# Pipeline one step shorter in a small attention, and the last sums moved from GpSimd to VectorE

## The chip, the cores and the metric

The kernel runs on one NeuronCore of one Trainium2 chip. The metric is device time in microseconds (us) of one launch; lower is better. PE is TensorE, ACT is ScalarE, DVE is VectorE, POOL is GpSimd, SP is SyncE, which here only issues DMAs. Each engine works through its own list of instructions in order, and the lists meet only at semaphores.

## The reference

The model is one transformer layer on x of 2 batches x 1024 tokens x 256 features, all in fp32.

```python
x = x + attn(cond_attention(x, bias, mask, ...), ...)   # two attentions in a row
x = x + ffn(moe(x, ...), w_router, w_block)             # mixture of experts, then a top-k block

# moe: softmax router over 8 experts, the best 2 per token, plus a shared expert; result y
# ffn, with x := y, per batch of L = 1024 tokens:
k = int(L * 0.75)
scores = einsum('bld,d->bl', x, w_router)
_, top_idx = top_k(scores, k)
selected = take_along_axis(x, top_idx[:, :, None], axis=1)
processed = gelu(einsum('bkd,de->bke', selected, w_block))
out = x.at[batch_idx, top_idx].set(processed)
```

So a token whose score is in the top three quarters gets gelu(y @ w_block), and the others keep y. With the residual, the last result is Z = X1 + gelu(y W) for a chosen token and Z = X1 + y for the rest.

The second attention (`attn`) has 8 heads with 4 features for query and key, leaky scores, and a softmax. This path of the kernel treats only the four row tiles that differ (two per batch); all others are alike and are held by one "null" row of 8 heads.

## The kernel before

Tokens lie in tiles of 128 on the partitions: NT = 16 tiles, TB = 8 per batch, and chunks c of 4 tiles (NC_ = 4 chunks). The kernel is a row of stages, each with a barrier behind it: the first attention (to about 125 us), the second one (`mix_few`, up to 191 us), and one long stage for the mixture of experts and the top-k block.

**The second attention, `mix_few`** (lines 553 to 1025). It has NSP = 8 steps, s = 0 to 7; a step is one batch, and two of the heads (x = 0, 1), each with 256 keys and two query tiles. The work of a step goes through the engines thus:

- PE `scores(s)`, L704, into one of three banks (`psS[(2s + x) % 3]`); it waits until `ttr` has read x = 0 of step s - 1
- ACT `relu(s)`, L797, into RA
- DVE `ttr(s)`, L930: the minimum of two forms of the score, which is the leaky score, and its row extreme, four instructions
- ACT the exponential, L811, four instructions
- PE transposes T(s), L739; DVE copies them out, PT, L1005
- PE the product with V, PV(s), L768, then, after each second step, ACT copies it (OTs, L836), PE turns it back (L777) and DVE scales it (`outputs`, L962), which lets POOL add it to the residual (L866)

PE issues in iteration s: `scores(s+2)`, T(s), PV(s-1). ACT issues in iteration s: the exponentials of s, then `relu(s+2)`, then the null row's or the OTs copy. DVE issues in iteration s: `ttr(s+2)`, the null row's work (L982 in s = 0, L1009 and L1012 in s = 3), the PT copies of s, then `weights` or `outputs`. POOL closes the stage: `null_part` (L857, L863, L866) four times and `early_part` (L871) twice, six additions each, in the order null 0, null 1, early 0, null 2, early 1, null 3.

**The end of the last stage.** Results of the experts come back from DRAM by four 1 MB loads into YR (L2328), two buffers; the load of chunk 2 waits for the sums of chunk 0, and that of chunk 3 for those of chunk 1. Then:

- DVE sums Y += weight x YR, L2749, eight instructions a chunk
- PE `result_turned(c)` (L2535) turns the chunk, ACT copies it to FT (L2618), PE `scores(c)` (L2543), ACT copies to SR (L2620), PE `own_scores(c)` (L2550) turns a row of scores into a column. Order on PE: turned(0), then for each c: scores(c), turned(c+1), own_scores(c)
- PE `through_block(c)`, L2558: four tiles of y @ w_block, each released by ACT's GELU (L2624) two tiles earlier. `masks_counted(b)`, L2574: 28 small matmuls that count, for each token, the larger scores. Order on PE: through_block(0), masks_counted(0), through_block(1), (2), (3), masks_counted(1)
- DVE `compare(b)`: for each of 8 tiles one comparison with the scores of the batch (L2762) and one of equal scores (L2765). `compare(1)` waits after its copy of SC for masks_counted(0), since it reuses GT. Then `choose(b)` (L2773 to L2777) gives sel, and `finish(b)` (L2783) writes Z
- POOL adds Z = X1 + Y (L2393) tile by tile as Y gets ready, and then GE = GE - Y (L2396) tile by tile as each GELU gets ready
- SP stores Z by chunks (L2332)

DVE's order is Y sums, compare(0), compare(1), choose(0), finish(0), choose(1), finish(1). It is written out by hand, as is every other queue here.

Of the kernel before, what the change touches and what calls it, by code (L numbers as in the profile page):

```python
# [8 lines left out]
ALU = mybir.AluOpType  # L9
# [3 lines left out]
P = 128  # L13
B, N, D = 2, 1024, 256
TB = N // P
NT = B * TB
KD = D // P
CH = 512
NC_ = B * N // CH
# [66 lines left out]
def program(nc, x, bias1, cond, mask, g_in, null_bias, wq1, wkv1, wo1, g_out, wq2T, bq2, wk2T, bk2, wv2T,  # L86
            bv2, gamma, wtT, wgT, w_gate, w_up, w_down, sw_gate, sw_up, sw_down, w_router, w_block, out):
    top = ExitStack()
    with top:
# [463 lines left out]
        def mix_few():  # L553
# [8 lines left out]
            with ExitStack() as st:  # L562
# [219 lines left out]
                def _(act):  # L782
# [18 lines left out]
                    relu(1)  # L801
                    for s in range(NSP + 1):
                        if s < NSP:
                            b, hh, js = step(s)
                            for x, j in enumerate(js):
                                h = 4 * hh + j
                                U = UU[s % 2][x]
                                for q in range(2):
                                    i = 2 * b + q
                                    act.wait_ge(ttr_done, 4 * s + 2 * x + q + 1)  # L810
                                    act.activation(U[:, q * KQ:(q + 1) * KQ], U[:, q * KQ:(q + 1) * KQ], ACT.Exp,  # L811
                                                   scale=-1.0, bias=nm[:, i, h:h + 1], accum_out=rs[:, i, h:h + 1]
                                                   ).then_inc(exp_done, 1)
# [4 lines left out]
                        if s + 2 < NSP:  # L818
                            relu(s + 2)
# [63 lines left out]
                def _(dve):  # L883
# [84 lines left out]
                    ttr(1)  # L968
                    for s in range(NSP + 2):
                        if s + 2 < NSP:  # L970
                            ttr(s + 2)
# [1181 lines left out]
        with ExitStack() as s3:  # L2153
# [6 lines left out]
            with ExitStack() as st:  # L2160
# [58 lines left out]
                sel = tensor(st, "sel", [P, NT])  # L2219
                GE = X  # L2220
# [19 lines left out]
                pool_done = sem(st, "pool_done")  # L2240
# [31 lines left out]

                SPACED = 2 * NT - 1
# [62 lines left out]
                def _(pool):  # L2336
# [20 lines left out]
                    def spaced(n):  # L2357

                        pool.memset(pause[:, :], 0.0).then_inc(pool_done, 1)  # L2359
                        pool.wait_ge(pool_done, n + 1)  # L2360
# [29 lines left out]

                    for t in range(NT):
                        pool.wait_ge(s_y, 2 * TT * (t // TT) + TT + t % TT + 1)
                        pool.tensor_tensor(Z[:, t, :], X1[:, t, :], Y[:, t, :], ALU.add).then_inc(pool_done, 1)  # L2393
                    for t in range(NT):
                        pool.wait_ge(s_ge, t + 1)
                        pool.tensor_tensor(GE[:, t, :], GE[:, t, :], Y[:, t, :], ALU.subtract).then_inc(pool_done, 1)  # L2396

                @blk.tensor
                def _(pe):
# [128 lines left out]
                    def result_turned(c):  # L2528
# [8 lines left out]

                    def scores(c):
# [24 lines left out]
                    result_turned(0)  # L2563
                    for c in range(NC_):
                        scores(c)
                        if c + 1 < NC_:
                            result_turned(c + 1)
                        own_scores(c)
# [9 lines left out]
                    through_block(0)  # L2578
                    masks_counted(0)
                    for c in range(1, NC_):  # L2580
                        through_block(c)
                    masks_counted(1)
# [44 lines left out]
                def _(dve):  # L2627
# [141 lines left out]
                    def choose(b):  # L2769
# [6 lines left out]
                                                psG[b][:, 1:TB], ALU.subtract), True)  # L2776
                        chain(dve.tensor_tensor(sel[:, ts], rank[:, ts], need[:, :], ALU.is_lt), True)  # L2777

                    def finish(b):
                        dve.wait_ge(pool_done, SPACED + b * TB + TB)  # L2780
                        for t in range(b * TB, b * TB + TB):
                            dve.wait_ge(pool_done, SPACED + NT + t + 1)
                            dve.scalar_tensor_tensor(out=Z[:, t, :], in0=GE[:, t, :], scalar=sel[:, t:t + 1],  # L2783
# [40 lines left out]
```

## Time and profile before

| | us |
|---|---|
| median of 3 runs | 391.59 (391.46 to 392.07) |
| the profiled execution | 392.07 |
| its span | 390.3 |
| PE busy | 308.1 (79%) |
| DVE busy | 205.9 (53%) |
| POOL busy | 182.2 (47%) |
| ACT busy | 135.7 (35%) |

The shares are averages over stages with different bounds. The profiled execution's time is 1.8 us more than its span, which begins with the first instruction and ends with the last. The granted clock of PE was 0.895 of full speed on average over the span.

### The profile page before, as it was taken

The numbers are of one execution on the slowest core, as the hardware profiler recorded it, in microseconds if no ns is written. First come the engines' busy times: TensorE is split into PE (matmuls) and PEld (weight loads), VectorE is DVE, ScalarE is ACT, GpSimd is POOL, SyncE is SP. The second block draws the span as 40 slices with busy tenths as digits, with TensorE's granted clock in tenths as the row PEclk, the third lists the DMA queues.
The fourth block names the chain that finished last, engine by engine and source line by source line (L and its number), as shares of the span: only waits on it lengthen the run. The fifth ranks groups of instructions, "written<-read, shape, count | busy, mean of one in ns | idle before, by whom it ended". The sixth has DMA issues, their size and how long they took to land.

```text
span 390.3 us, 5777 instructions
## 1 busy us (share of the span) xinstructions
PE 308.1 (79%) x1625; PEld 210.9 (54%) x1625; DVE 205.9 (53%) x730; ACT 135.7 (35%) x428; POOL 182.2 (47%) x306
## 2 busy tenths in 40 slices
PE   0399999988998977996384799919999998058890
PEld 0246766646765744543342456517888886035680
DVE  0724554531732445687157455514555554099996
ACT  0246677663011167562120000003555555014440
POOL 1308998862020000128701878751666666166380
PEclk9999999999999675599698599988999999559996
DMA  4879930000029500000100222224555541542006
GB/s 127 252 188 292 301 98 3 2 0 3 0 85 317 126 0 0 3 0 0 29 1 0 94 93 85 91 86 138 159 158 163 152 129 54 180 149 103 0 2 216
DMA packets 36185, 37.84 MB, mean 97 GB/s; under 512 B 5422, under 2 KB 31791, under 8 KB 36146
## 3 DMA queue, kind: packets, MB, share of 16 engines
q1 hardware_dynamic: 31762, 28.90, 25.4%
q0 software_dynamic: 3408, 8.41, 6.2%
q8 instruction: 17, 0.28, 0.3%
q10 hardware_dynamic: 976, 0.08, 0.2%
q14 instruction: 22, 0.18, 0.2%
HBM read 21.74 MB, written 16.55 MB: 98 GB/s over the span
## 4 chain that ended last, share of the span: by engine, by line
PE 23%; POOL 10%; DVE 9%; DMA 4%; issue 3%; ACT 1%; DVEq 0%; POOLq 0%; SPq 0%
PE psU L2490 9%; PE psY L2508 4%; POOL XS L2370 4%; POOL XS L2379 4%; DVE Y L2749 3%; DMA YR<-YS 3%; PE psG L2480 2%; POOL pause L2359 2%; DVE WGU L2783 2%; DVE GT L2762 2%; PE psY L2500 1%; PE psU L2558 1%; PE psG L2414 1%; PE psU L2414 1%; DVE eqj L2765 1%
## 5 line engine op out<-in xcount | busy, mean ns | idle before, releaser
L2387 POOL DMA_INDIRECT YS<-YB,IB x39 | 38.4, 984 | 35.0 <-issue 23.2
L2490 PE MATMUL psU<-WGU,XT 128*128 x156 | 41.2, 388 | 0.1
L2600 ACT COPY XT<-psG 128x256 f32<-128x256 f32 x39 | 14.7, 378 | 64.0 <-PE psG L2480 64.0
L1196 POOL TENSOR_SCALAR UU<-UU,rs 128x257 f32<-128x257 f32 x32 | 29.8, 931 | 0.0
L1361 ACT ACTIVATE UU<-UU,nm 128x129 f32<-128x129 f32 x64 | 28.4, 452 | 0.7 <-DVE nm L1470 0.7
L2490 PEld LDWEIGHTS psU<-WGU,XT 128*128 128x128 f32 x156 | 27.2, 194 | 2.7 <-issue 0.5
L1470 DVE CUSTOM_DVE_ANT_0 UU<-psS,BI 128x129 f32<-128x129 f32 x64 | 19.1, 355 | 16.7 <-PE psS L1249 16.7
L1195 POOL TENSOR_SCALAR UU<-UU,rs 128x129 f32<-128x129 f32 x32 | 19.6, 612 | 16.0 <-DVE rs L1480 15.8
L2370 POOL DMA_INDIRECT XS<-AI,SI x16 | 15.7, 981 | 23.8 <-DVE SI L2689 19.7
L857 POOL TENSOR_TENSOR T<-Vn,wn 128x128 f32<-128x128 f32 x8 | 3.0, 398 | 48.0 <-DVE wn L953 48.0
L2733 DVE TENSOR_SCALAR LK<-psU 128x128 f32<-128x128 f32 x39 | 11.3, 291 | 25.7 <-PE psU L2490 25.6
L2749 DVE SCALAR_TENSOR_TENSOR Y<-YR,W,Y 128x256 f32<-128x256 f32 x32 | 18.3, 643 | 12.2 <-DMA YR<-YS 12.2
L2508 PE MATMUL psY<-WD,HT 128*128 x78 | 23.4, 382 | 0.0
L2425 PE MATMUL psY<-SD,HH 128*128 128x256 f32 x64 | 17.1, 415 | 7.9 <-DVE HH L2715 7.9
L930 DVE CUSTOM_DVE_ANT_0 UU<-psS,RA,NL 128x256 f32<-128x256 f32 x32 | 13.7, 480 | 16.2 <-ACT RA L797 13.7
L2480 PE MATMUL psG<-ident,XB 128*128 128x128 f32 x78 | 15.3, 282 | 8.7 <-DMA XB<-XS 8.7
L2425 PEld LDWEIGHTS psY<-SD,HH 128*128 128x128 f32 x64 | 13.1, 207 | 12.8 <-issue 10.3
L1488 DVE COPY PT<-psTt 128x384 f32<-128x384 f32 x16 | 8.9, 555 | 20.3 <-PE psTt L1320 20.3
L2393 POOL TENSOR_TENSOR WGU<-AI,Y 128x256 f32<-128x256 f32 x16 | 12.9, 835 | 14.3 <-DVE Y L2749 14.3
L2480 PEld LDWEIGHTS psG<-ident,XB 128*128 128x128 f32 x78 | 11.2, 146 | 13.0 <-issue 9.3
L2607 ACT COPY HT<-psY 128x128 f32<-128x128 f32 x39 | 10.3, 265 | 21.6 <-PE psY L2500 21.6
L2379 POOL DMA_INDIRECT XS<-AI,SI x16 | 15.5, 969 | 4.4 <-POOL pause L2359 4.4
(313 smaller groups left out, 733.9 us busy)
## 6 DMA issues: line engine op xcount, KB each, us to landing
XS<-PZ SPq DMA_DIRECT2D x1, 5011.5 KB, 20.1
XB<-XS SPq DMA_DIRECT2D x39, 128.5 KB, 2.1
YR<-YS SPq DMA_DIRECT2D x4, 1024.0 KB, 5.4
BI<-in_bias SPq DMA_DIRECT2D x4, 512.0 KB, 8.0
out_dram<-WGU SPq DMA_DIRECT2D x4, 512.0 KB, 3.0
X<-in_x SPq DMA_DIRECT2D x2, 768.0 KB, 10.3
BI<-in_bias SPq DMA_DIRECT2D x4, 256.0 KB, 7.5
Wo<-in_wo SPq DMA_DIRECT2D x1, 1024.0 KB, 7.4
```

The costliest lines, as they stand in the source:

```text
L1195: pool.tensor_scalar(U[:, he, 0:W1], U[:, he, 0:W1], rs[:, d, 2 * he:2 * he + 1], None, ALU.mult)
L1196: pool.tensor_scalar(U[:, he, W1:WU], U[:, he, W1:WU], rs[:, d, 2 * he + 1:2 * he + 2], None, ALU.mult).then_inc(n_done, 1)
L1361: act.activation(U[:, he, cols], U[:, he, cols], ACT.Exp, scale=-1.0, bias=nm[:, d, n:n + 1], accum_out=rs[:, d, n:n + 1]).then_inc(exp_do ...
L1470: dve.tensor_tensor_reduce(out=U[:, he, cols], in0=psS[2 * (d % 2) + he][:, cols], in1=BI[:, h, cols], scale=-1.0, scalar=-NEG, op0=ALU.ad ...
L2370: pool.indirect_dma_start(XS[:, :], bass.IndirectOffsetOnAxis(ap=SI[:, 0, t:t + 1], axis=0), AI[:, t, :], None).then_inc(s_g0[t // TB], 16)
L2379: pool.indirect_dma_start(XS[:, :], bass.IndirectOffsetOnAxis(ap=SI[:, 1, t:t + 1], axis=0), AI[:, t, :], None).then_inc(s_g1, 16)
L2387: pool.indirect_dma_start(YS[:, :], bass.IndirectOffsetOnAxis(ap=IB[:, b, n:n + 1], axis=0), YB[i][:, n, :], None, bounds_check=2 * NTOK - ...
L2425: mm = pe.matmul(psY[c % 2][:, t, :], HH[n % 2][:, t * P:(t + 1) * P], SD[:, m, :], start=m == 0 and t % 2 == 0, stop=m == NS_ - 1, skip_g ...
L2480: mm = pe.transpose(psG[b % 2][:, (k * SUB + n) * P:(k * SUB + n + 1) * P], XB[b % RING][:, n, k * P:(k + 1) * P], ident[:, :])
L2490: mm = pe.matmul(psU[b % 2][:, n * D:(n + 1) * D], XT[b % 2][:, k, n * P:(n + 1) * P], WGU[:, k, bass.ds(which[b], 1), :].rearrange("p a m ...
L2508: mm = pe.matmul(result(b)[:, n * D:(n + 1) * D], HT[b % 2][:, n * P:(n + 1) * P], WD[:, bass.ds(which[b], 1), :].rearrange("p a d -> p (a ...
L2749: dve.scalar_tensor_tensor(out=Y[:, t, :], in0=YR[c % 2][:, t % TT, k, :], scalar=W2[:, k, t:t + 1], in1=Y[:, t, :], op0=ALU.mult, op1=ALU ...
```

## The change

Four things are changed together.

1. In `mix_few`, ACT's relu and DVE's ttr run one step ahead instead of two, and both now stand at the head of an iteration. PE's order is as before.
2. POOL's 32 additions at the end are gone. DVE's `finish` instead makes two passes over the eight tiles of a batch: Z = GE x sel + X1, then a wait for these, then Z = Y x nsel + Z. A new small instruction gives nsel, the opposite of sel.
3. On PE, the turning of chunk c stands directly ahead of its scores, and own_scores(c) behind scores(c+1).
4. On PE, through_block(0) and (1) stand ahead of masks_counted(0).

The semaphore `pool_done` is replaced by `s_space` for POOL's pauses alone.

```diff
@@ ACT, mix_few
                     relu(0)
-                    relu(1)
                     for s in range(NSP + 1):
+                        if s + 1 < NSP:
+                            relu(s + 1)
...
-                        if s + 2 < NSP:
-                            relu(s + 2)
@@ DVE, mix_few
-                    ttr(1)
                     for s in range(NSP + 2):
-                        if s + 2 < NSP:
-                            ttr(s + 2)
+                        if s + 1 < NSP:
+                            ttr(s + 1)
@@ POOL, last stage
-                    for t in range(NT):
-                        pool.wait_ge(s_y, 2 * TT * (t // TT) + TT + t % TT + 1)
-                        pool.tensor_tensor(Z[:, t, :], X1[:, t, :], Y[:, t, :], ALU.add).then_inc(pool_done, 1)
-                    for t in range(NT):
-                        pool.wait_ge(s_ge, t + 1)
-                        pool.tensor_tensor(GE[:, t, :], GE[:, t, :], Y[:, t, :], ALU.subtract).then_inc(pool_done, 1)
@@ PE, last stage
-                    result_turned(0)
-                    for c in range(NC_):
-                        scores(c)
-                        if c + 1 < NC_:
-                            result_turned(c + 1)
-                        own_scores(c)
+                    for c in range(NC_ + 1):
+                        if c < NC_:
+                            scores(c)
+                        if c >= 1:
+                            own_scores(c - 1)
...
-                    through_block(0)
-                    masks_counted(0)
-                    for c in range(1, NC_):
-                        through_block(c)
-                    masks_counted(1)
+                    for b in range(B):
+                        for c in range(NC_ // B):
+                            through_block(NC_ // B * b + c)
+                        masks_counted(b)
@@ DVE, last stage
+                        chain(dve.tensor_tensor(nsel[:, ts], rank[:, ts], need[:, :], ALU.is_ge))
                         chain(dve.tensor_tensor(sel[:, ts], rank[:, ts], need[:, :], ALU.is_lt), True)
 
                     def finish(b):
-                        dve.wait_ge(pool_done, SPACED + b * TB + TB)
                         for t in range(b * TB, b * TB + TB):
-                            dve.wait_ge(pool_done, SPACED + NT + t + 1)
-                            dve.scalar_tensor_tensor(out=Z[:, t, :], in0=GE[:, t, :], scalar=sel[:, t:t + 1],
+                            dve.wait_ge(s_ge, t + 1)
+                            chain(dve.scalar_tensor_tensor(out=Z[:, t, :], in0=GE[:, t, :], scalar=sel[:, t:t + 1],
+                                                           in1=X1[:, t, :], op0=ALU.mult, op1=ALU.add))
+                        after()
+                        for t in range(b * TB, b * TB + TB):
+                            dve.scalar_tensor_tensor(out=Z[:, t, :], in0=Y[:, t, :], scalar=nsel[:, t:t + 1],
                                                      in1=Z[:, t, :], op0=ALU.mult, op1=ALU.add).then_inc(s_z, 1)
```

In the new order PE's `scores(c)` begins with the lines of the old `result_turned(c)`.

## Rows read from the trace of the kernel before

**Rows 1.** Chain that ended last, from the last sums on: start, us, what.
```profile
359.73 0.67 PE psG L2535 x4
...
369.06 1.29 DVE GT L2762 x2
```

**Rows 2.** Timeline of DVE, last stage: start, us, line, operation, tiles [idle before].
```profile
340.64 9.05 DVE L2749 SCALAR_TENSOR_TENSOR Y<-YR,W,Y 128x256 f32<-128x256 f32 x16 [11.49 <-DMA YR<-YS]
...
359.60 0.15 DVE L2756 COPY SC<-psY 128x8 f32<-128x8 f32 x1
...
365.54 0.35 DVE L2765 SCALAR_TENSOR_TENSOR eqj<-SR,SC,low 128x128 f32<-128x128 f32 x1
...
378.30 0.17 DVE L2773 TENSOR_REDUCE rank<-cnt 128x8 f32<-128x16 f32 x1
...
378.96 4.20 DVE L2783 SCALAR_TENSOR_TENSOR WGU<-X,sel,WGU 128x256 f32<-128x256 f32 x8
...
383.67 3.25 DVE L2783 SCALAR_TENSOR_TENSOR WGU<-X,sel,WGU 128x256 f32<-128x256 f32 x8
```

**Rows 3.** L2765 alone in compare(0), compare(1): stretch, length, busy (instructions), clock.
```profile
359.60:368.70 9.10, 3.61 (x16) 1.00 0.00 0
369.00:378.25 9.25, 3.79 (x16) 1.00 0.01 2
```

**Rows 4.** Costliest groups of the page, the sums: busy, mean ns | idle before.
```profile
L2749 DVE SCALAR_TENSOR_TENSOR Y<-YR,W,Y 128x256 f32<-128x256 f32 x32 | 18.3, 643 | 12.2 <-DMA YR<-YS 12.2
```

**Rows 5.** Timeline of PE, last stage.
```profile
344.97 1.94 PE L2535 MATMUL psG<-ident,Y 128*128 128x128 f32 x8 [14.34 <-DVE Y L2749]
...
353.59 1.98 PE L2543 MATMUL psY<-FT,wr_m 128*128 128x512 f32 x4 [0.33 <-ACT FT L2618]
355.41 1.04 PE L2535 MATMUL psG<-ident,Y 128*128 128x128 f32 x8
356.38 0.40 PE L2550 MATMUL psY<-ident,SR 1*128 1x1 f32 x4
357.23 1.98 PE L2543 MATMUL psY<-FT,wr_m 128*128 128x512 f32 x4 [0.45 <-ACT FT L2618]
...
368.10 0.84 PE L2574 MATMUL psG<-one_b,GT 128*128 128x1 bf16 x28
368.80 10.61 PE L2558 MATMUL psU<-WB,FT 128*128 128x256 f32 x48
```

**Rows 6.** Timeline of POOL, second attention.
```profile
177.45 0.72 POOL L866 TENSOR_TENSOR AI<-T 128x256 f32<-128x256 f32 x1 [3.10 <-DVE T L962]
...
190.29 0.72 POOL L866 TENSOR_TENSOR AI<-T 128x256 f32<-128x256 f32 x1
```

**Rows 7.** Timeline of PE, second attention.
```profile
145.08 2.07 PE L704 MATMUL psS<-KE,QE 4*128 4x256 f32 x8 [0.29 <-DVE nm L930]
149.15 2.10 PE L739 MATMUL psTt<-ident,UU 128*128 128x128 f32 x8 [1.99 <-ACT UU L811]
...
157.46 1.92 PE L768 MATMUL psO<-PT,V 128*32 128x256 f32 x8
159.31 2.08 PE L704 MATMUL psS<-KE,QE 4*128 4x256 f32 x8
...
171.68 0.66 PE L739 MATMUL psTt<-ident,UU 128*128 128x128 f32 x4 [0.40 <-ACT UU L811]
```

**Rows 8.** Timeline of ACT, second attention.
```profile
147.44 0.49 ACT L825 ACTIVATE UU<-UU,nm 8x256 f32<-8x256 f32 x1
...
159.43 0.37 ACT L836 COPY OTs<-psO 128x256 f32<-128x256 f32 x1 [1.68 <-PE psO L768]
```

**Rows 9.** L930 over the stage: duration in ns, min/median/max, first and last start.
```profile
L930 DVE CUSTOM_DVE_ANT_0 UU<-psS,RA,NL x32: 475/480/484, 130.1 to 174.4; 128x256 f32<-128x256 f32 x32
```

**Rows 10.** PE alone where its clock rises: stretch, length, busy (instructions), clock.
```profile
164.00:165.00 1.00, 1.00 (x4) 0.56 0.00 0
165.00:166.00 1.00, 1.00 (x11) 1.00 0.00 0
```

More of the change, by code:

```diff
@@ L2219, in program @@
                 sel = tensor(st, "sel", [P, NT])
+                nsel = tensor(st, "nsel", [P, NT])
                 GE = X
@@ L2239, in program @@
                 s_i1 = sem(st, "s_i1")
-                pool_done = sem(st, "pool_done")
+                s_space = sem(st, "s_space")
                 s_g1 = sem(st, "s_g1")
@@ L2271, in program @@
                 blk = st.enter_context(nc.Block())
-                SPACED = 2 * NT - 1
                 def bank(c, k):
@@ L2357, in spaced @@
                     def spaced(n):
-                        pool.memset(pause[:, :], 0.0).then_inc(pool_done, 1)
-                        pool.wait_ge(pool_done, n + 1)
+                        pool.memset(pause[:, :], 0.0).then_inc(s_space, 1)
+                        pool.wait_ge(s_space, n + 1)
                     home = AI[:, :, D:D + 1].bitcast(I32)
@@ L2526, in _, with scores @@
                     pe.wait_ge(s_wr, 2)
-                    def result_turned(c):
+                    def scores(c):
                         pe.wait_ge(s_y, 2 * TT * (c + 1))
@@ L2536, in result_turned @@
                             mm.then_inc(s_yt, 1)
-                    def scores(c):
                         pe.wait_ge(s_ft, KD * (c + 1))
```

## The prediction, made before the changed kernel ran

> **What bounds the kernel now.** I read the chain of waits from its end, then each engine's timeline around the two places that the change touches. From 359.6 us to the end the chain goes through PE once, from the last turned chunk at 359.73 to the counts, and stays on DVE from 369.06 on [rows 1]. DVE's two compares, two chooses and two finishes follow each other with almost no idle time [rows 2]. The one stop is ahead of compare(1)'s first comparison, at 369.06, where it waits for PE's counts, which began at 368.10 [rows 1, 5]. DVE's last instruction ends at 386.92, and 3.4 us for the last store follow. So here every added DVE instruction counts in full, and so does every us by which PE's counts come later than DVE needs them.
>
> The second attention ends with POOL: from its wait for DVE's `outputs` of group 1, which ended at 177.45, it works on almost without a stop until 191.01 [rows 6]. That DVE result comes out of PE's chain of steps. Up to 165 us PE ran at 1.2 GHz (granted clock 0.50) and from there on at 2.4 GHz [rows 10]. In the slow part it is busy without a gap from 149.15 on, so PE's own work sets the pace there and the look-ahead of two steps hides ACT and DVE [rows 7]. What moves the end of group 1's steps moves the stage; what comes later has cover by POOL's 13.6 us.
>
> **Second attention, one step less of look-ahead.** No work is added; what changes is who waits. PE still asks for scores(s+2) at the head of iteration s, and these need x = 0 of ttr(s+1), two instructions at 0.41 us apart, 0.8 in all (each lasts 0.48 and they overlap) [rows 9]. Before, ttr(s+1) was done an iteration earlier. Now it is at the head of DVE's iteration s, and its relu at the head of ACT's iteration s. I replay the queues with the durations of the rows.
>
> (a) scores(3) began at 145.08 [rows 7]. Now relu(2) stands behind the null row's exponentials on ACT, which ended at 147.9 [rows 8], and which themselves come 1.8 us earlier because relu(2) and ttr(2), 1.0 and 1.6 us, no longer stand ahead of the null row's relu and sums. So relu(2) starts at 146.2, ttr(2) at 146.7, and scores(3) at about 147.7, 2.6 later. But T(1) had waited 1.99 us for its exponentials anyway [rows 7]; they are ready at 148.7 or so and it now follows scores(3) at 149.8. Net 0.7.
>
> (b) scores(4) loses nothing: PE has 4 us of T(1) and PV(0) while DVE does PT(1) and ttr(3).
>
> (c) scores(5) began at 159.31, right behind PV(1), which ended at 159.38 [rows 7]. Now it needs ttr(4), that needs relu(4), and this stands behind the OTs copy, which waits for PV(1) itself. The path from PV(1)'s end to scores(5) is OTs 0.3 [rows 8], relu 0.5, ttr 0.8 and 0.07 for each of three hand-overs: 1.8 us.
>
> (d) scores(6) needs ttr(5), behind DVE's `outputs` of group 0, which waits for PE's turn-back: 0.07 + 0.4 + 0.8 + 0.07 = 1.35.
>
> (e) scores(7) is like (c), 1.8, but T(5)'s waits for the exponentials, 0.40 [rows 7] and about as much again for its second half, vanish: 1.1.
>
> Sum 0.7 + 1.8 + 1.35 + 1.1 = 4.95 us on the `outputs` of group 1. PE's clock matters here. It rose in the trace while PE did the null row's product in iteration 3 [rows 10]. If it rises at the same piece of work, the whole sum counts; if at the same time of day, some 2.5 us of work that was slow before falls into the fast part and halves, which gives back up to 2. From the same replay with a rise 0.9 us behind that piece I get 4.6, and 2.5 with an unmoved rise. I take 4.7. Bounds: below 0.5 (clock fast throughout, where the waits (c) to (e) fall on time that PE has), above 7 (a rise one iteration later). The two later groups are 4 to 5 us ahead of POOL's need, so they stay hidden.
>
> On the clock: the row says that PE was busy without a gap from 149.15 to 164.9 and still ran at 1.2 GHz [rows 7, 10]. The Trainium skill ("TensorE: Matmul & The Clock Gate", What's actually happening) says that the throttled state is the default and activity releases it. By that the three new gaps would work against the rise, and could keep the slow clock to the end of the stage; this is rival 2.
>
> **End of the last stage.** (f) Y sums. The 16 instructions of the first two chunks took 9.05 us, 0.57 each, while POOL added; eight finish instructions without POOL took 3.25, 0.406 each [rows 2]. Without POOL all 32 go at 0.406: chunk 0's sums end 0.9 earlier, chunk 1's 2.5 earlier, and with the loads that wait for them (5.4 us each by the page) the last chunk's end moves from 359.6 to about 356. This gain is not usable, because compare(0) also waits for own_scores(1), which is now behind scores(2). PE's chain, which began at 344.97, starts 0.9 earlier: scores(1) at 352.7 instead of 353.59, and so to 354.7, own_scores(0) 0.4, turned(2) 1.0 up to 356.1, 0.8 for ACT's copies, scores(2) 1.98 up to 358.9, own_scores(1) 0.4 [rows 5]: 359.3, and DVE starts at 359.4 instead of 359.60 [rows 2]. Gain 0.2.
>
> (g) compare(0) took 9.1. Its L2765 was busy 3.61 us; eight uncollided pairs of instruction and read-out are 8 x 0.36 = 2.9 (one lasts 0.35, its read-out ends 0.01 later) [rows 2, 3], so 0.7 was POOL's doing. Now 8.4: it ends at 367.8.
>
> (h) The wait. turned(3) follows at 359.3 instead of 359.73 [rows 1], and what is behind it on PE, scores(3) and through_block, 0.4 earlier as well. But eight tiles instead of four now stand ahead of the counts. A tile costs 10.61 / 12 = 0.88 us [rows 5], so the counts begin at 368.10 - 0.4 + 3.5 = 371.2, and DVE at 0.96 behind that, as before, at 372.2. Before 369.06: +3.1. DVE idles for about 4 us.
>
> (i) compare(1) and the gap behind it took 9.24 up to 378.30; less the excess 3.79 - 2.9 = 0.9 it is 8.35 and choose(0) starts at 380.5, +2.2.
>
> (j) finish. choose(0) 0.66 plus 0.15 for nsel; 16 instructions instead of 8 at 0.406 = 6.5 and 0.1 for the wait between the passes (before 4.12 from 378.96 to 383.08, of which 0.87 was POOL's): ends at 387.9. choose(1) with nsel 0.75, finish(1) 6.6 (before 3.25): 395.2. Against 386.92 this is +8.3. The last store follows as before. The GELUs end near 380, well ahead of use; masks_counted(1) needs the last comparison and has 7 us of cover.
>
> **Sum.** 4.7 + 8.3 = 13.0 us on the profiled execution's 392.07 gives 405.1. That execution was 0.5 above the median of the three runs, so 404.6.
>
> **Rivals.**
> 1. The look-ahead is cheap: PE's clock rises early or unmoved and the new waits cost 0.5 to 2.5. For it: POOL has a long tail and ACT and DVE are far from full. Against it: (c) and (d) are waits for PE's own last result, which nothing covers. 391.6 + 8.3 + 1.5 = 401.4. Chance 0.17.
> 2. The slow clock stays to the end of the stage. PE's work from 165 to the turn-back of group 1 at 175.7 was about 9 us at the fast clock and would double: 5 + 9, and 1 for group 3 that then shows behind POOL, 15 us. 391.6 + 8.3 + 15 = 415. For it, PE did not get up through 15 busy us before; against it, the same null product comes again. Chance 0.08.
> 3. The wait (h) is smaller, because PE's chain comes earlier with DVE's sums (clock up sooner in the last stage, own_scores(1) not the gate): at best all of the 3.6 us of (f) reach compare(0) and through_block. 404.6 - 3.4 = 401.2. Chance 0.1.
> 4. Other side: DVE's bare work sets the end. POOL's collisions cost it 18.3 - 32 x 0.406 = 5.3 in the sums [rows 4], 1.6 in the compares and 0.9 in finish(0), 7.8 in all; added are 16 x 0.406 + 0.5 = 7.0. If PE is never waited for and the look-ahead is free, the time is 391.6 - 0.8 = 390.8. It decides only if the counts of batch 0 are there when compare(0) ends, and they have eight tiles ahead of them. Chance 0.02.
> 5. Nothing measurable happens (gains and losses cancel between rivals 1, 3 and 4). 391.6. Chance 0.02.
>
> **How the numbers follow.** The forecast has 0.61 and its own range is 402 to 407. The range of 8 in 10 takes in rivals 1 and 3 in part: 400.5 to 409. About 0.2%, 0.8 us, is what a measurement of this kernel can tell from no change. Slower by more than that 0.96, within it 0.02, faster 0.02.
>
> **What would show it.** In the trace after: `outputs` of group 1 near 182 instead of 177; gaps of PE ahead of L704 near 160, 168 and 173 of 1.3 to 1.8 us, put down to DVE; POOL's last L866 near 195.7. In the last stage, DVE idle for 3 to 4 us ahead of compare(1)'s first L2762; the finish instructions 32 at 0.41, with no L2765 above 0.36. It would be wrong if own_scores(1) is not what releases compare(0), if PE's clock rises at another piece of work, or if the stage's end is not on POOL's queue behind group 1.

## The result, and the profile after

The changed kernel is slower: median 405.17 us of four runs (403.06 to 409.50) against 391.83 us; ratio 1.032, 95% interval 1.025 to 1.040. The forecast was 404.6 us in 400.5 to 409. The profiled execution took 403.21 us with a span of 401.5, against 392.07 and 390.3. The ratios with an interval, here and below, compare only executions in the fast state, while the medians are of all, and in the job of e5, e8, e10 and e13, where four fast executions of the kernel before took 387.0 to 388.7 us, these ratios come out higher than the quotients of the medians.

Two lengths cut that difference up, and are used for every run below. **A** is the second attention, from PE's first `scores(0)` to POOL's last addition to the residual (PE's first instructions of `mix_few` are earlier, at 113.4 us before and 114.5 after). **T** is the last stage's end, from DVE's first sum of YR to DVE's last instruction. Before they were A = 127.26 to 191.01 = 63.75 us [rows 6] and T = 340.64 to 386.92 = 46.28 us [rows 2]. After, A = 128.41 to 194.07 = 65.7 and T = 344.72 to 398.07 = 53.35. So the last stage gave 7.1 of the 11.2 us of span, and the second attention 1.9. The rest is 1.15 ahead of the second attention and 1.0 between the two, in code that the change doesn't touch; over the runs below the start of A varied from 126.3 to 128.5 and the stretch between A and T from 149.6 to 151.2.

PE in the second attention of the changed kernel (timeline: start and duration in us, line, operation, tiles, and in brackets the idle time before and its releaser), which answers to [rows 7]:

```profile
147.39 2.08 PE L704 MATMUL psS<-KE,QE 4*128 4x256 f32 x8 [3.09 <-DVE nm L929]
149.39 1.97 PE L739 MATMUL psTt<-ident,UU 128*128 128x128 f32 x8
...
158.69 1.13 PE L704 MATMUL psS<-KE,QE 4*128 4x256 f32 x8 [1.90 <-DVE nm L929]
...
167.17 1.13 PE L704 MATMUL psS<-KE,QE 4*128 4x256 f32 x8 [1.63 <-DVE nm L929]
...
172.22 1.13 PE L704 MATMUL psS<-KE,QE 4*128 4x256 f32 x8 [1.90 <-DVE nm L929]
```

The four gaps of the prediction are there, put down to DVE's ttr: 3.09 instead of 0.29 us ahead of scores(3), then 1.90, 1.63 and 1.90 ahead of scores(5), (6) and (7). POOL's waits for DVE's `outputs` of groups 1 and 2, and its last addition (timeline of POOL), which answer to [rows 6]:

```profile
179.85 0.73 POOL L865 TENSOR_TENSOR AI<-T 128x256 f32<-128x256 f32 x1 [7.21 <-DVE T L961]
...
186.94 0.73 POOL L865 TENSOR_TENSOR AI<-T 128x256 f32<-128x256 f32 x1 [0.59 <-DVE T L961]
...
193.35 0.72 POOL L865 TENSOR_TENSOR AI<-T 128x256 f32<-128x256 f32 x1
```

Counted from scores(0), group 1 is 1.25 us later than before (51.44 against 50.19 us), and what POOL does behind it takes 0.7 more (14.2 against 13.6), because it now waits 0.59 us for group 2. Before, the same addition had no wait, as DVE had been done 1.0 us earlier, at 182.87 (timelines of DVE and POOL):

```profile
182.38 0.49 DVE L962 TENSOR_TENSOR T<-psO,rg 128x128 f32<-128x128 f32 x2 [0.67 <-PE psO L777]
...
183.88 0.74 POOL L866 TENSOR_TENSOR AI<-T 128x256 f32<-128x256 f32 x1
```

The end of the last stage, DVE and then PE (timelines), which answer to [rows 2] and [rows 5]:

```profile
344.72 6.43 DVE L2735 SCALAR_TENSOR_TENSOR Y<-YR,W,Y 128x256 f32<-128x256 f32 x16 [11.36 <-DMA YR<-YS]
353.20 6.42 DVE L2735 SCALAR_TENSOR_TENSOR Y<-YR,W,Y 128x256 f32<-128x256 f32 x16 [2.05 <-DMA YR<-YS]
362.78 0.17 DVE L2742 COPY SC<-psY 128x8 f32<-128x8 f32 x1 [3.16 <-PE psY L2538]
...
371.04 0.16 DVE L2742 COPY SC<-psY 128x8 f32<-128x8 f32 x1
375.46 1.28 DVE L2748 TENSOR_SCALAR_CACHE_REDUCE GT<-SR,SC 128x1024 bf16<-128x1024 f32 x1 [4.26 <-PE psG L2561]
...
383.70 0.17 DVE L2759 TENSOR_REDUCE rank<-cnt 128x8 f32<-128x16 f32 x1
...
384.38 3.26 DVE L2769 SCALAR_TENSOR_TENSOR WGU<-X,sel,AI 128x256 f32<-128x256 f32 x8
387.68 3.26 DVE L2773 SCALAR_TENSOR_TENSOR WGU<-Y,nsel,WGU 128x256 f32<-128x256 f32 x8
```

```profile
358.61 1.09 PE L2525 MATMUL psG<-ident,Y 128*128 128x128 f32 x8
360.42 1.98 PE L2531 MATMUL psY<-FT,wr_m 128*128 128x512 f32 x4 [0.73 <-ACT FT L2604]
362.34 0.40 PE L2538 MATMUL psY<-ident,SR 1*128 1x1 f32 x4
...
367.48 7.17 PE L2546 MATMUL psU<-WB,FT 128*128 128x256 f32 x32
374.49 0.84 PE L2561 MATMUL psG<-one_b,GT 128*128 128x1 bf16 x28
```

DVE's sums without POOL beside them take 6.43 us for 16 (0.40 each, before 9.05), and end at 359.62, 14.9 us after the first instead of 19. DVE then waits 3.16 us for own_scores(1), which stands behind scores(2) at 362.34, and later 4.26 us for the counts, which stand behind eight tiles. The two finishes are now four passes of eight instructions at 3.26 us a pass.

### The profile page after: what moved, and what is told of

Read it like the earlier page. It is cut to its first block, busy times and chain, and to the rows that moved or that the text cites. A ratio compares the mean times of both kernels' runs of the same rounds, so it can differ in the third digit from the quotient of the medians.

```text
span 401.5 us, 5763 instructions
## 1 busy us (share of the span) xinstructions
PE 306.8 (76%) x1625; PEld 209.7 (52%) x1625; DVE 206.0 (51%) x748; ACT 135.8 (34%) x428; POOL 157.3 (39%) x274
## 4 chain that ended last, share of the span: by engine, by line
PE 25%; POOL 10%; DVE 7%; issue 4%; DMA 3%; ACT 1%; POOLq 0%; DVEq 0%; SPq 0%
PE psU L2480 8%; POOL XS L2367 4%; PE psY L2498 4%; POOL XS L2376 4%; PE psY L2531 2%; PE psG L2470 2%; PE psU L2546 2%; POOL pause L2356 2%; DVE WGU L2769 2%; DVE GT L2748 1%; DVE WGU L2773 1%; DMA YR<-YS 1%; PE psY L2490 1%; PE psG L2525 1%; ACT FT L2604 1%
## 5 line engine op out<-in xcount | busy, mean ns | idle before, releaser
L2480 PE MATMUL psU<-WGU,XT 128*128 x156 | 42.1, 394 | 0.1
L1359 ACT ACTIVATE UU<-UU,nm 128x129 f32<-128x129 f32 x64 | 28.4, 452 | 0.7 <-DVE nm L1468 0.7
L1468 DVE CUSTOM_DVE_ANT_0 UU<-psS,BI 128x129 f32<-128x129 f32 x64 | 19.1, 356 | 17.8 <-PE psS L1247 17.8
L856 POOL TENSOR_TENSOR T<-Vn,wn 128x128 f32<-128x128 f32 x8 | 3.0, 401 | 43.9 <-DVE wn L952 43.8
L2415 PEld LDWEIGHTS psY<-SD,HH 128*128 128x128 f32 x64 | 13.1, 207 | 12.8 <-issue 10.3
L2735 DVE SCALAR_TENSOR_TENSOR Y<-YR,W,Y 128x256 f32<-128x256 f32 x32 | 12.9, 481 | 13.4 <-DMA YR<-YS 13.4
L704 PE MATMUL psS<-KE,QE 4*128 4x256 f32 x64 | 11.1, 471 | 10.2 <-DVE nm L929 10.2
L2376 POOL DMA_INDIRECT XS<-AI,SI x16 | 15.6, 972 | 4.4 <-issue 3.1
L2599 ACT COPY YB<-psY 128x256 f32<-128x256 f32 x39 | 14.5, 372 | 6.7 <-PE psY L2498 5.8
## 6 DMA issues: line engine op xcount, KB each, us to landing
XB<-XS SPq DMA_DIRECT2D x39, 128.5 KB
```

What stands on the lines that cost most here:

```text
L1359: act.activation(U[:, he, cols], U[:, he, cols], ACT.Exp, scale=-1.0, bias=nm[:, d, n:n + 1], accum_out=rs[:, d, n:n + 1]).then_inc(exp_do ...
L1468: dve.tensor_tensor_reduce(out=U[:, he, cols], in0=psS[2 * (d % 2) + he][:, cols], in1=BI[:, h, cols], scale=-1.0, scalar=-NEG, op0=ALU.ad ...
L2376: pool.indirect_dma_start(XS[:, :], bass.IndirectOffsetOnAxis(ap=SI[:, 1, t:t + 1], axis=0), AI[:, t, :], None).then_inc(s_g1, 16)
L2415: mm = pe.matmul(psY[c % 2][:, t, :], HH[n % 2][:, t * P:(t + 1) * P], SD[:, m, :], start=m == 0 and t % 2 == 0, stop=m == NS_ - 1, skip_g ...
L2480: mm = pe.matmul(psU[b % 2][:, n * D:(n + 1) * D], XT[b % 2][:, k, n * P:(n + 1) * P], WGU[:, k, bass.ds(which[b], 1), :].rearrange("p a m ...
```

## The experiments

Each kernel is the kernel before with the edit shown. In the table the time is the median, set against the median of the kernel before in the same job (391.98 for e1 to e4, 392.66 for e5, e8, e10 and e13, 391.83 for e6, e9, e12 and e14); A and T are from its profile, in us.

| run | edit | time | against before | A | T |
|---|---|---|---|---|---|
| before | | | | 63.75 | 46.28 |
| e1_ahead | part 1 | 401.28 | +9.3 | 73.1 | 46.1 |
| e2_adds | part 2 | 395.20 | +3.2 | 61.9 | 49.1 |
| e3_turn | part 3 | 391.95 | 0.0 | 61.8 | 46.05 |
| e4_counts | part 4 | 394.43 | +2.4 | 63.7 | 48.4 |
| e10_adds_turn | parts 2, 3 | 396.41 | +3.8 | 63.5 | 50.4 |
| e5_tail | parts 2, 3, 4 | 399.85 | +7.2 | 63.9 | 53.9 |
| e8_defer | POOL's additions after the sums | 391.40 | -1.3 | 63.4 | 45.2 |
| e13_defer_early | the same, counts behind 2 tiles | 391.56 | -1.1 | 57.9 | 43.9 |
| e6_dve1 | part 1 on DVE only | 398.19 | +6.4 | 68.85 | 46.05 |
| e12_ahead_twice | part 1, transposes doubled | 400.80 | +9.0 | 66.4 | 46.1 |
| e14_defer_twice | e13_defer_early, transposes doubled | 390.92 | -0.9 | 63.7 | 45.4 |
| e9_after | the changed kernel | 402.90 | +11.1 | 65.6 | 53.4 |

**Part 1 alone, e1_ahead.** ACT's relu and DVE's ttr one step ahead.

```diff
-                    relu(1)
                     for s in range(NSP + 1):
+                        if s + 1 < NSP:
+                            relu(s + 1)
...
-                        if s + 2 < NSP:
-                            relu(s + 2)
@@ DVE
-                    ttr(1)
                     for s in range(NSP + 2):
-                        if s + 2 < NSP:
-                            ttr(s + 2)
+                        if s + 1 < NSP:
+                            ttr(s + 1)
```

> The kernel before with part 1 of the change alone: relu and ttr of the second attention run one step ahead, the last stage is as before. Theory (the waits of PE for relu and ttr are on the path, as in (a) to (e) of the prediction): +4.7 us in the sum of the prediction; by the trace after, whose stage ended 3.5 us later counted from its own start, +3.5 to +4.5. The runs should scatter by some us (the changed kernel's went from 403.1 to 409.5), since the new gaps leave it open when PE's clock rises. Rival (the second attention is cheap and the scatter and the loss sit in the last stage): +0 to +1.5, and as steady as the kernel before.

The 3.5 us in this expectation do not come out of the profiles: counted from scores(0), and also from PE's first instruction of the stage, the stage ended 1.9 us later.

Measured +9.3 us (ratio 1.022, interval 1.018 to 1.025), twice the forecast; T is unchanged. The gaps are those of the changed kernel (3.09, 1.91, 1.64, 1.90), yet A is 73.1 instead of 65.7. The instructions are the same; what differs is PE's clock. The scatter came out smaller than expected, 399.8 to 402.4. PE alone in five stretches (stretch, length, busy (instructions), granted clock, DMA share, GB/s), first the kernel before, then the changed one, part 1 alone, and e13_defer_early, whose second attention is that of the kernel before to the letter:

```profile
127.00:141.00 14.00, 12.30 (x48) 0.76 0.34 85
141.00:153.00 12.00, 9.71 (x40) 0.50 0.00 0
153.00:165.00 12.00, 12.00 (x51) 0.51 0.01 3
165.00:174.00 9.00, 8.28 (x57) 1.00 0.00 0
174.00:181.00 7.00, 5.21 (x37) 1.00 0.00 0
```

```profile
127.00:141.00 14.00, 12.30 (x60) 0.84 0.54 128
141.00:153.00 12.00, 8.91 (x40) 0.50 0.00 0
153.00:165.00 12.00, 10.10 (x62) 0.84 0.01 3
165.00:174.00 9.00, 5.46 (x41) 1.00 0.00 0
174.00:181.00 7.00, 7.00 (x27) 0.51 0.00 0
```

```profile
127.00:141.00 14.00, 12.29 (x49) 0.76 0.36 92
141.00:153.00 12.00, 8.74 (x38) 0.51 0.00 0
153.00:165.00 12.00, 10.09 (x45) 0.50 0.01 3
165.00:174.00 9.00, 7.36 (x39) 0.80 0.00 0
174.00:181.00 7.00, 5.10 (x28) 0.85 0.00 0
```

```profile
127.00:141.00 14.00, 11.56 (x54) 0.88 0.39 94
141.00:153.00 12.00, 9.39 (x44) 0.57 0.00 0
153.00:165.00 12.00, 11.27 (x84) 1.00 0.01 3
165.00:174.00 9.00, 6.80 (x44) 1.00 0.00 0
174.00:181.00 7.00, 3.44 (x24) 1.00 0.00 0
```

Each row is a time of PE at 1.2 GHz (0.50), at 2.4 GHz (1.00) or partly at each. From 141 us on, the clock of the kernel before rose once, at 164.9, and stayed up until PE had no more work in the stage. With part 1 it rose at 153.5 in the changed kernel's profile and at 168.6 in that of part 1 alone, and in both it fell again while PE still had work (0.51 at 174 to 181 in the second fence, 0.85 in the third). In e13_defer_early the unchanged queues saw the rise at 151.9, and A was 57.9 instead of 63.75. All five profiles that have the new look-ahead of DVE also show the clock at 1.2 GHz for almost 7 us within 173 to 186; in the nine without it the clock, once up at 165.4 or before, stays up until PE's work in the stage is over. (Two of these nine, e8_defer and e10_adds_turn, also had an earlier rise at 158 that was lost from 161 or 162 to 165.)

Not all of the difference in A lies at that rise. The first row of each fence holds an earlier time at 1.2 GHz: 127.3 to 134.2 before and much the same in part 1 alone, but only 129.6 to 133.0 in the changed kernel's profile and 128.0 to 131.4 in e13_defer_early. It is worth 1.65 us: with the unchanged look-ahead scores(3) begins 17.8 us behind scores(0) where this time is long (before) and 16.1 to 16.2 where it is short (e2_adds, e3_turn, e13_defer_early); with the new one it is 20.6 (part 1 alone) and 19.0 (the changed kernel). So of the 5.8 us between the kernel before and e13_defer_early 1.7 come before scores(3) and 4.1 after it, and of the 7.4 between part 1 alone and the changed kernel 1.6 and 5.8. It also means that the changed kernel's A is better set against e2_adds and e3_turn, 61.9 and 61.8, where the first slow time was as short: part 1 then cost 3.8 us in that profile, not 1.9, and in the profile of part 1 alone, against the kernel before, 9.4.

Part 1 alone also shows a second place of the loss. POOL, timeline:

```profile
193.32 0.73 POOL L865 TENSOR_TENSOR AI<-T 128x256 f32<-128x256 f32 x1 [2.24 <-DVE T L961]
```

Of its 9.4 us, 7.0 are on the `outputs` of group 1, and 2.35 are behind them, nearly all of it this wait for group 2.

**Part 2 alone, e2_adds.** POOL's additions gone, finish in two passes.

```diff
-                        pool.tensor_tensor(Z[:, t, :], X1[:, t, :], Y[:, t, :], ALU.add).then_inc(pool_done, 1)
...
-                        pool.tensor_tensor(GE[:, t, :], GE[:, t, :], Y[:, t, :], ALU.subtract).then_inc(pool_done, 1)
...
+                            dve.scalar_tensor_tensor(out=Z[:, t, :], in0=Y[:, t, :], scalar=nsel[:, t:t + 1],
...
```

> The kernel before with part 2 alone: POOL's 32 additions are gone, finish makes two passes with sel and nsel; PE's order is as before. Theory (DVE's tail is the bound, but without POOL's collisions DVE's sums end near 356 and, with own_scores(1) still ahead of scores(2), compare(0) starts there too, 3.6 earlier; compares 0.75 and 0.9 shorter; 16 instructions at 0.406 and two nsel more, 7.0): about +1.6 us, of which the profile shows DVE's compare(0) starting about 3.5 earlier than before relative to the first sum. Rival (the 16 added instructions count in full, as POOL's collisions cost nothing that is on the path): +6 to +7.

Measured +3.2 us (ratio 1.006, 1.002 to 1.009), T +2.8, about twice the 1.6 that was expected. compare(0) started 15.6 us after the first sum instead of 19.0, as expected, but compare(1)'s first comparison only 26.5 instead of 28.4:

```profile
356.98 0.16 DVE L2748 COPY SC<-psY 128x8 f32<-128x8 f32 x1
...
367.92 1.28 DVE L2754 TENSOR_SCALAR_CACHE_REDUCE GT<-SR,SC 128x1024 bf16<-128x1024 f32 x1 [2.53 <-PE psG L2566]
```

The theory had overlooked that the last chunk's turning stands behind scores(2) on PE. With faster sums DVE stops being the one that sets the pace, and a wait of 2.53 us for PE's counts opens (timeline of DVE). The rival, 6 to 7, did not come true either.

**Part 3 alone, e3_turn.** The new order of turned, scores and own_scores.

```diff
...
-                        scores(c)
-                        if c + 1 < NC_:
-                            result_turned(c + 1)
-                        own_scores(c)
+                        if c < NC_:
+                            scores(c)
+                        if c >= 1:
+                            own_scores(c - 1)
```

> The kernel before with part 3 alone: PE turns chunk c directly ahead of its scores and puts own_scores(c) behind scores(c+1). Theory (with POOL's collisions still there DVE's sums end at 359.6, just when own_scores(1) would now be done): 0 to +0.3 us. Rival (the order itself costs PE time): +1 to +3.

Measured 0.0 (ratio 1.002, 0.999 to 1.006), T -0.2. As expected, alone it costs nothing that can be measured.

**Part 4 alone, e4_counts.** The counts of a batch behind all eight of its tiles.

```diff
-                    through_block(0)
-                    masks_counted(0)
-                    for c in range(1, NC_):
-                        through_block(c)
-                    masks_counted(1)
+                    for b in range(B):
+                        for c in range(NC_ // B):
+                            through_block(NC_ // B * b + c)
+                        masks_counted(b)
```

> The kernel before with part 4 alone: through_block(0) and (1) ahead of masks_counted(0). Theory (four more tiles at 0.87 us stand ahead of the counts that compare(1) waits for): DVE's wait ahead of compare(1) grows from 0.2 to about 3.6 us; finish(0) then starts after POOL's last addition and loses its 0.9 of collisions: +2.6 us. Rival (the counts have cover): 0 to +0.5.

Measured +2.4 (ratio 1.005, 1.002 to 1.007), T +2.1; +2.6 was expected. The theory holds: compare(1)'s first comparison began 12.7 us after compare(0)'s instead of 9.3.

**Parts 2 and 3, e10_adds_turn, and parts 2, 3 and 4, e5_tail.**

> The kernel before with parts 2 and 3 (additions on DVE, new order of turning and own scores), the counts as before. Theory (part 3 costs only once the collisions are gone: compare(0) then waits for own_scores(1) behind scores(2), as in the trace after, where it started 0.9 earlier than before instead of 3.4; but the start of compare(1) hangs on PE's chain either way): span from first sum to DVE's end 49 to 50 us, +3 to +4 in time. Rival (part 3 costs nothing in company either): the same as part 2 alone, 49.1 us.

> The kernel before with parts 2, 3 and 4, that is the changed kernel with the old look-ahead. Theory (the last stage's loss is as in the trace after, whose DVE ended 53.35 us behind its first sum against 46.28 before): DVE's span from first sum to end about 53.3 us, +7.1, the time +7 us; the prediction's sum said +8.3. Rival (the parts alone gave 2.8, -0.2 and 2.1 in that span, and they add): +4.7.

With part 2, part 3 makes T 1.3 us longer (49.1 to 50.4), and part 4 another 3.5 (50.4 to 53.9). The times are +3.8 (ratio 1.024, 1.018 to 1.030) for parts 2 and 3, and +7.2 (ratio 1.028, 1.021 to 1.036) for parts 2, 3 and 4; by the medians the quotients are 1.010 and 1.018. The +3.2 of part 2 alone is from another job, so the step of part 3 rests on T.

T too has a part that is the clock's. PE's clock rose 10.2 to 10.3 us after the first sum in the profiles of e2_adds, e3_turn, e4_counts, e9_after and the changed kernel, and 11.9 to 12.1 in those of the kernel before, e10_adds_turn, e5_tail and e8_defer. PE's counts began 25.5 us after the first sum in e2_adds (early rise), 26.0 in e8_defer (late rise, PE's order also that of before) and 26.9 in e10_adds_turn (late rise, part 3). So of the 1.3 us some 0.5 goes with the clock and 0.9 with part 3.

The parts don't add: alone they come to 2.8 - 0.2 + 2.1 = 4.7, all three with the early rise; together they are 7.1 with the early rise (the changed kernel, 53.35) and 7.6 with the late one (e5_tail). What DVE gains at the end of the sums is slack that parts 3 and 4 eat. In e5_tail DVE (timeline) waits twice, as in the changed kernel:

```profile
359.88 0.17 DVE L2744 COPY SC<-psY 128x8 f32<-128x8 f32 x1 [2.95 <-PE psY L2540]
...
372.57 1.28 DVE L2750 TENSOR_SCALAR_CACHE_REDUCE GT<-SR,SC 128x1024 bf16<-128x1024 f32 x1 [4.27 <-PE psG L2563]
```

**POOL's additions deferred, e8_defer, and the counts earlier as well, e13_defer_early.**

```diff
-                        pool.wait_ge(s_y, 2 * TT * (t // TT) + TT + t % TT + 1)
+                        if t == 0:
+                            pool.wait_ge(s_y, 2 * NT)
                         pool.tensor_tensor(Z[:, t, :], X1[:, t, :], Y[:, t, :], ALU.add).then_inc(pool_done, 1)
@@ the second kernel, on PE
...
-                    through_block(0)
+                    through_block(range(0, 2))
                     masks_counted(0)
-                    for c in range(1, NC_):
-                        through_block(c)
+                    through_block(range(2, NT))
```

> The kernel before, but POOL's 16 additions Z = X1 + Y wait until all 32 sums of DVE are done, instead of following them tile by tile. Nothing else changes. Theory (POOL's collisions held DVE's sums back by 3.4 us, and then PE's chain is what the counts wait for, as in the run with part 2 alone, where compare(1) started 1.9 earlier): DVE's sums end about 3.4 earlier, a wait of about 2 us opens ahead of compare(1), and the time falls by 1.5 to 2 us. Rival (the collisions only move into the compares): 0.

> The same as the run with POOL's additions deferred, and in addition masks_counted(0) stands behind two tiles of y @ w_block instead of four. The opposite of part 4. Theory (compare(1) waits for the counts once the sums are faster, and two tiles are 1.75 us): 1.5 to 1.8 us less than with the deferral alone, 3 to 3.7 us under the kernel before. Rival (the counts then wait for compare(0)'s last mask and hold the tiles up, so that finish(1) waits): no gain over the deferral alone.

T fell by 1.05 and 2.4 us. The second figure is not steady: e14_defer_twice below has the same last stage and a T of 45.4, only 0.9 less than before, because DVE waited 3.83 us for a load into YR where it waited 2.18 in e13_defer_early. The profile of e13_defer_early is also the fastest of its eleven runs, 385.29 us where the others took 390.3 to 394.0, so its A of 57.9 is not typical. In time neither kernel can be told from the kernel before (ratios 1.002, 0.996 to 1.008, and 1.006, 1.000 to 1.011; the medians are 1.3 and 1.1 lower). The scatter of the second attention hides the gain: the kernel before itself ran from 387.0 to 395.9 in this job. Both gained less than expected. The collisions of DVE and POOL moved, in part, into the compares: compare(0) of e8_defer took 10.15 us from one copy of SC to the next, before 9.10, while the sums of two chunks fell from 9.05 to 6.42. L2765 of [rows 2], in e8_defer at line 2766 (duration in ns, min/median/max, first and last start), and the changed kernel, which has no additions on POOL:

```profile
L2766 DVE SCALAR_TENSOR_TENSOR eqj<-SR,SC,low x16: 342/535/912, 357.1 to 376.6; 128x128 f32<-128x128 f32 x16
```

```profile
L2751 DVE SCALAR_TENSOR_TENSOR eqj<-SR,SC,low x16: 345/348/355, 364.2 to 383.2; 128x128 f32<-128x128 f32 x16
```

The comparison L2762 doesn't collide: its first lasted 1.28 us both in e8_defer, with POOL's additions beside it, and in the changed kernel, without. The Trainium skill ("SBUF — State Buffer", Who interferes with whom) says that a DVE instruction with two SBUF inputs contends with a GpSimd instruction that reads SBUF, and one with a single input outside the two-port modes doesn't. The traces agree: the sums, the equality and finish, which lengthen beside POOL, read two tensors, and the comparison reads one.

**DVE one step ahead, ACT two, e6_dve1.** Only DVE's hunk of part 1.

```diff
-                    ttr(1)
...
-                        if s + 2 < NSP:
-                            ttr(s + 2)
+                        if s + 1 < NSP:
+                            ttr(s + 1)
```

> The kernel before, with DVE's ttr one step ahead as in the change, but ACT's relu still two steps ahead, and so ahead of the OTs copy. Theory (the gap ahead of scores(5) and scores(7) comes from relu standing behind the OTs copy, 1.8 us each, as in (c) and (e) of the prediction): these two gaps shrink to under 1 us at the slow clock, the one ahead of scores(6) of about 1.6 stays, the stage ends 2 to 4 us earlier than in the run with part 1 whole, so +2 to +6 against before, by the clock. Rival (ttr behind the PT copies alone makes the gaps): as part 1 whole, +9.

Measured +6.4 (ratio 1.013, 1.008 to 1.018), just above the theory's +2 to +6 and well under the rival's +9; A 68.85. The gaps, PE's timeline:

```profile
158.86 1.13 PE L704 MATMUL psS<-KE,QE 4*128 4x256 f32 x8 [1.25 <-DVE nm L930]
...
167.14 1.17 PE L704 MATMUL psS<-KE,QE 4*128 4x256 f32 x8 [1.39 <-DVE nm L930]
...
172.63 1.13 PE L704 MATMUL psS<-KE,QE 4*128 4x256 f32 x8 [0.77 <-DVE nm L930]
```

With relu no longer behind the OTs copy, the gaps ahead of scores(5) and (7) shrink from 1.90 to 1.25 and 0.77, while those ahead of (3), 3.41, and (6), 1.39, stay of the same kind. So relu's place explains part of the two gaps, and what is left of them is DVE's own queue: theory and rival both hold in part. The 4.3 us by which A is under that of part 1 alone are not the gaps' alone, since the clock rose at 154.5 here and at 168.6 there.

**Transposes doubled, e12_ahead_twice and e14_defer_twice.** In steps 0 to 3 each transpose of T(s) is issued twice to the same place.

```diff
...
+                                        for _ in range(2 if s <= 3 else 1):
-                                        mm = pe.transpose(psT[x][:, (2 * kb + q) * P:(2 * kb + q + 1) * P],
+                                            mm = pe.transpose(psT[x][:, (2 * kb + q) * P:(2 * kb + q + 1) * P],
...
```

> Part 1 alone, and in addition PE issues each transpose of the exponentials in steps 0 to 3 twice (into the same place, so 4 x 8 more transposes and the same result). Theory (what the gaps of part 1 cost is mostly PE's slow clock, which stayed from 141 to 169 us and came back twice in the profile of part 1): if the additional full transposes bring the fast clock before 155, the second attention, 73.1 us from scores(0) to POOL's last addition in that run, falls to 62 to 66 in spite of up to 4 to 8 us more of PE work, and the time by 5 us or more under part 1 alone. Rival (the gaps themselves are the loss, or the clock doesn't answer to this work): the stage gets 3 to 8 us longer.

> The kernel before with POOL's additions deferred and the counts behind two tiles, as tried, and with each transpose of steps 0 to 3 of the second attention issued twice. Theory (the early fast clock is what made the one profile of the run with early counts 6 us shorter in the second attention, 57.9 us instead of 63.8, its clock rose at 152): a stage of 58 to 60 us in most runs, time 385 to 387, 5 to 7 under the kernel before. Rival (as for the run with part 1 and doubled transposes): the stage gets longer, 394 to 400 us.

e12_ahead_twice: A fell from 73.1 to 66.4, but the time only from +9.3 to +9.0 over before (ratio 1.020, 1.015 to 1.026); the profile is the fastest of seven runs (396.2 of 396.2 to 402.3), so A is not typical of them. e14_defer_twice: A 63.7, no change against before, median 390.92 (ratio 0.999, 0.996 to 1.002) instead of the 385 to 387 that were expected.

The added transposes did bring more of the fast clock. The mean granted clock over the span was 0.904 to 0.917 in all twelve runs of e14_defer_twice, where the eleven of e13_defer_early, the same kernel but for the transposes, had 0.882 to 0.900 and once 0.916; with part 1 it was 0.889 to 0.905 instead of 0.877 to 0.882. What the faster clock gave, the added work took: in the profile of e14_defer_twice the clock rose at 154.4, but scores(4) began 28.3 us after scores(0) instead of 25.8. No version beats the kernel before measurably.

**The changed kernel again, e9_after.**

> The changed kernel once more, in the same job as the kernel before, for the spread of its runs. Theory (the last stage costs +7 to +7.6 in every run, and the second attention +2.5 to +9.5 by when PE's clock rises): times from 401 to 410 with a median of 405 to 408, and the profile's last stage, from DVE's first sum to its last instruction, within 0.6 of 53.35 us. Rival (the second attention's loss is fixed, near 3.5): 403 to 404, as in the first profile.

Median 402.90, six runs in two groups: four from 402.24 to 402.90, two at 408.35 and 408.89. T is 53.4. With before at 391.83 and the last stage's +7.2, part 1's +9.3 would give 408.3, where the upper group lies, while the profile of the lower group has A = 65.6. The mean granted clock of the runs separates the groups too: 0.891 to 0.895 in the lower and 0.875 and 0.871 in the upper; in the four runs of the result it was 0.891 and 0.886 at 403.34 and 403.06 us, and 0.875 and 0.871 at 407.01 and 409.50. So the upper group had more time at 1.2 GHz. That this time lay in the second attention is argued and not shown, since no profile is of the upper group.

## Why the prediction came out, step by step

- (a), (c), (d), (e), the gaps: right in place and releaser. Predicted 2.6 later for scores(3), then 1.8, 1.35, 1.8; measured gaps 3.09 (0.29 before), 1.90, 1.63, 1.90.
- What these gaps cost further on, with the clock at 1.2 GHz on both sides, was right too up to scores(5): in part 1 alone scores(4) came 0.6 us later than before (predicted 0.7) and scores(5) 2.6 later (predicted 2.5), counted from scores(0). From there on it was more: scores(6) 4.8 later (predicted 3.85), scores(7) 6.8 and group 1 7.0 (predicted 4.95), with the clock at 1.2 GHz up to 168.6 where it had been up from 164.9.
- The term of 4.7 for the second attention: mis-sized. The profile of the changed kernel shows 1.9 (3.8 against the profiles that began the stage with the same short slow time), that of part 1 alone 9.4, beyond even the bound of 7. The step that failed is the clock. I took one rise, at the same piece of work or close to it, and a fast clock from there on. The runs showed that the unchanged list already has its rise anywhere from 151.9 to 165.4 (A 57.9 to 63.9), and that after the new gaps the clock falls again while PE works. The premise that PE ran at 1.2 GHz up to 165 us was also incomplete: [rows 10] begins at 164, and from 134.2 to 141 the clock was at 2.4 GHz.
- The cover of the later groups: wrong for group 2. "4 to 5 us ahead of POOL's need" was true of group 3 (5.5 us), but DVE had group 2 ready at 182.87 and POOL added it at 183.88, 1.0 us later. POOL waited 0.59 us for it in the changed kernel and 2.24 in part 1 alone.
- So the forecast was met in part by luck. The profiles differ by 1.9 + 7.1 and 2.15 in code that the change doesn't touch, together 11.1 us, where the sum had 4.7 + 8.3 = 13.0. The median of 405.17 lay 13.3 above before because two of the four runs were of the slower group. 404.6 itself is a time at which no run lay: of ten runs of the changed kernel in two jobs, six took 402.24 to 403.34 us and four 407.01 to 409.50. By medians, part 1 added 9.3 us alone; the whole change added 11.1 and its last stage alone 7.2, each in a job of its own, which leaves about 4 for part 1 in company.
- Rival 2 named the mechanism, a slow clock kept by gaps, at 15 us. It came in pieces and was far cheaper: part 1 alone lost 9.4 us in all, where the prediction's waits without it came to 4.95, and 2.35 of the 9.4 is the wait for group 2.
- (f): the sums' end moved by 4.1 us against the first sum (predicted 3.6), and compare(0) waited for own_scores(1), as said. It started 0.9 earlier relative to the first sum, not 0.2: in this profile PE's clock rose 10.2 us after the first sum instead of 12.0. In e5_tail, where it rose at 11.9, it was 0.35.
- (g), (i): the compares took 8.26 (from one copy of SC to the next) and 8.24 instead of 9.1 and 9.24; predicted 8.4 and 8.35.
- (h): DVE's wait was 4.26, predicted 4; the counts began 29.8 us after the first sum instead of 27.5, +2.3 where +3.1 was said; most of the difference is the 0.7 by which (f) was short.
- (j): choose(0) to choose(1) 7.15, predicted 7.4; the last part 7.22, predicted 7.35.
- Sum of the last stage 8.3, measured 7.1 twice and 7.6 without part 1.
- Rival 1 (cheap look-ahead, 0.5 to 2.5 us) fits the changed kernel's profile by its 1.9, and not once the first slow time is taken out (3.8), and rival 4 was wrong on its condition: PE's counts did make DVE wait.

## What to carry to other kernels

Take away a collision or speed up one engine only after asking what is next: here DVE's sums ended 4 us sooner and the gain went into two waits, because the same change had put more of PE's work ahead of what DVE waits for. Queue order is cheap while its consumer is late, and is paid once the consumer gets faster, so parts tried one by one add up to less than the whole. Where PE's work is short and its clock is slow for a part of a stage, gaps of 1.6 to 3.1 us in it have a price that varies from run to run, and one profile can't give it: set each profile beside one whose clock ran alike, and look at the granted clock of every run. Cover has to be read for each consumer by itself; here it was 5.5 us for one group and 1.0 for the one before it.

## What the runs showed of the hardware

- A kernel's unchanged stage, with the same list of instructions, lasted 57.9 or 63.75 us by how long PE's clock was at 1.2 GHz: 128.0 to 131.4 and 141.6 to 151.9 us in the one, 127.3 to 134.2 and 141.0 to 164.9 in the other. The kernel before, steady within 0.6 us in its first four runs, ranged from 386.6 to 397.0 in a job of thirty.
- PE, busy without a gap from 149.15 to 164.9 in the kernel before, was at 1.2 GHz all that time [rows 7, 10], and in e13_defer_early the same list brought the rise at 151.9. The Trainium skill ("TensorE: Matmul & The Clock Gate", What's actually happening) says that activity releases the throttle. e14_defer_twice agrees in direction: with more transposes the mean granted clock was 0.904 or more in all twelve runs. Why the same list brought the rise 13 us apart stays open: no run separates it.
- 16 additions on POOL beside DVE's sums made these 0.57 instead of 0.40 us each; with the additions deferred (e8_defer) the sums were back at 0.40, and the longest equality test took 912 instead of 355 ns.
